# A tile's inputs in two parts, each with its own scale, semaphore and first-layer products

**Profile.** How to read it: one execution, slowest core, us unless ns; L and a number is a source line. 1 busy time by engine, 2 the same in 40 slices (tenths; PEclk the granted TensorE clock), 3 DMA queues, 4 the chain that set the end, 5 groups by cost and what they waited for, 6 DMA issues and landing times.

```text
span 716.0 us, 21639 instructions
## 1 busy us (share of the span) xinstructions
PE 646.4 (90%) x9452; PEld 582.4 (81%) x9452; DVE 474.7 (66%) x1370; ACT 306.7 (43%) x494; POOL 418.7 (58%) x437
## 2 busy tenths in 40 slices
PE   0059699997999999999999999999999999899998
PEld 0049599997999999999999999999999955454468
DVE  5879244757484765858496575749466788879670
ACT  0076455143534642553464345345433535434340
POOL 5777777777777777777777777777720003124100
PEclk9999799999999999999999999999999999999995
DMA  8963445544553535355335454646320376358400
GB/s 313 407 142 38 105 69 106 129 48 75 98 134 42 136 42 134 44 132 131 43 71 107 70 110 68 137 40 140 38 50 3 149 294 254 139 190 304 187 2 1
DMA packets 25630, 84.51 MB, mean 118 GB/s; under 512 B 9904, under 2 KB 10304, under 8 KB 21184
## 3 DMA queue, kind: packets, MB, share of 16 engines
q0 software_dynamic: 13312, 19.20, 24.5%
q1 hardware_dynamic: 12224, 63.94, 22.8%
HBM read 57.68 MB, written 25.42 MB: 116 GB/s over the span
## 4 chain that ended last, share of the span: by engine, by line
PE 79%; DVE 11%; POOL 3%; ACT 3%; issue 2%; DMA 1%; SPq 0%; DVEq 0%
PE acc L1133 18%; PE acc L1134 18%; PE acc L1135 18%; PE tp L1164 5%; PE yb L1209 4%; POOL nat L406 3%; PE tiny L1401 2%; DVE xT_sb L715 2%; PE tp L1133 2%; PE tp L1134 2%; PE tp L1135 2%; ACT xT_sb L439 2%; PE side L1172 1%; PE side L1171 1%; PE side L1140 1%
## 5 line engine op out<-in xcount | busy, mean ns | idle before, releaser
L406 POOL DMA_INDIRECT nat<-table,index x416 | 393.5, 946 | 131.1 <-issue 126.2
L1133 PE MATMUL acc<-xT_sb,arena 128*128 128x128 f16 x2304 | 405.4, 220 | 3.6 <-DVE xT_sb L715 3.6
L1134 PE MATMUL acc<-xT_sb,arena 128*128 128x128 f16 x2304 | 405.3, 220 | 0.0
L1135 PE MATMUL acc<-xT_sb,arena 128*128 128x128 f16 x2304 | 405.3, 220 | 0.0
L1133 PEld LDWEIGHTS acc<-xT_sb,arena 128*128 128x128 f16 x2304 | 228.1, 99 | 4.4 <-DVE arena L723 4.4
L1134 PEld LDWEIGHTS acc<-xT_sb,arena 128*128 128x128 f16 x2304 | 226.5, 98 | 1.5
L1135 PEld LDWEIGHTS acc<-xT_sb,arena 128*128 128x128 f16 x2304 | 226.4, 98 | 0.0
L451 ACT ACTIVATE arena<-acc,vec_sb,iv_h 128x128 f32<-128x128 f32 x128 | 57.7, 457 | 181.9 <-PE acc L1221 181.4
L785 DVE SCALAR_TENSOR_TENSOR yb<-spread,vec_sb,yb 128x256 f32<-128x256 f32 x304 | 126.8, 482 | 7.1 <-PE yb L1209 5.5
L414 POOL TENSOR_TENSOR arena<-arena 128x512 f16<-128x512 f32 x16 | 24.5, 1528 | 129.9 <-ACT arena L586 129.9
L439 ACT ACTIVATE xT_sb<-tp,sc_x 128x512 f16<-128x512 f32 (+1 forms) x77 | 49.6, 665 | 84.2 <-DVEq L708 59.7
(11 more groups left out here) (275 smaller groups left out, 880.0 us busy)
## 6 DMA issues: line engine op xcount, KB each, us to landing
x_spill<-nat SPq DMA_DIRECT2D x10, 1176.5 KB, 6.9
arena<-w1t SPq DMA_DIRECT2D x4, 2048.0 KB, 17.6
h_spill<-arena SPq DMA_DIRECT2D x16, 512.0 KB, 3.4
nat<-table,index POOLq DMA_INDIRECT x416
arena<-h_spill SPq DMA_DIRECT2D x3, 2048.0 KB, 8.4
xt_spill<-xT_sb SPq DMA_DIRECT2D x4, 1216.0 KB, 5.6
nat<-xt_spill SPq DMA_DIRECT2D x4, 1216.0 KB, 6.6
w_raw<-x_spill SPq DMA_DIRECT2D x4, 1176.5 KB, 5.8
```

The source lines that it names most:

```text
L406: nc.gpsimd.indirect_dma_start(nat[:, s, f * E:(f + 1) * E], None, table_rows, bass.IndirectOffsetOnAxis(ap=index[:, t, f:f + 1], axis=0), ...
L1133: mm(out, w(0), x(0), start=first, stop=False)
L1134: mm(out, w(0), x(1), start=False, stop=False)
L1135: return mm(out, w(1), x(0), start=False, stop=last)
```

**Starting point.**

| what | value |
|---|---|
| median of 3 runs | 716.42 us (715.09 to 719.2) |
| profiled execution, its own time | 717.76 us |
| its span in the profile | 716.0 us |
| PE busy | 646.4 us (90%) |
| DVE, ACT, POOL busy | 474.7, 306.7, 418.7 us |
| chain that ended last, PE's share | 79% |
| first product of the first layer | 50.85 us |
| gathers of tile 0 landed, turns begin | 41.57 us |

**Reference program.**

```python
emb = emb_tables[arange(26)[None, :], categorical_input]          # (2048, 26, 90)
x = concatenate([emb.reshape(B, -1), numerical_input], axis=1)    # (2048, 2353)
h = bn(relu(x @ w1.T + b1), g1, be1)                              # 1024
h = bn(relu(h @ w2.T + b2), g2, be2)                              # 512
h = h @ w3.T + b3                                                 # 256
xc = x
for i in range(3):
    s = xc @ cross_alphas[i]
    xc = xc * s[:, None] + cross_bias[i] + xc
z = bn(concatenate([xc, h], axis=1), bn_g, bn_b)
return sigmoid(z @ wf.T + bf)
```

**Patch.** The 5 groups of a tile are split into a first part (groups 0 and 1, 8 blocks, from the first 12 fields) and a second (groups 2 to 4, 11 blocks). Each part has its own gather semaphore, squares, total and scale, and its own products: TensorE runs all 8 blocks of outputs over the first part, then `between_parts`, then all 8 over the second. ScalarE moves the first part's sums out with the bias added (`first_part`), VectorE adds the second part's (`combine`), and ScalarE applies the relu afterwards, on four blocks at once. The turns of tile t + 1's first part stand among tile t's second-part products; those of its second part stand in its own `between_parts`. For tile 0, the first part is scaled and turned while the first layer's weights are still being looked through. The dots, the row numbers and the last sums take two scales per tile. The turns of y stand at other places, `EARLY` goes from 5 to 3, and the last tile's second part is evicted in three groups of blocks. The diff, cut:

```diff
+    PARTS = (range(0, 2), range(2, GROUPS))
+    KS = tuple(range(GK * part[0], min(KT, GK * (part[-1] + 1))) for part in PARTS)
+    FIELDS = -(-(KS[0][-1] + 1) * PT // E)
...
+        SUM_H_AT, ASK_AT = 26, 44
+        SHIFT2_AT = {20: 0, 24: 1, 28: 2, 32: 3}
+        DOTS_AT, SPREAD_AT, TURN_AT, SUM_X_AT = 14, 50, {58: 0, 60: 1}, 68
+        Y_AT, Y_AT_LAST = {2: 0, 12: 1, 36: 2}, {2: 0, 12: 1, 36: 2, 52: 3}
+        EARLY = 3
+        LAST_BLOCKS = [range(0, 3), range(3, 6), range(6, 8)]
...
-        def acc_bank(t, m):
-            if t == 0:
-                return acc[m // TB][:, (m % TB) * PT:(m % TB + 1) * PT]
-            return acc[m % 2][:, 0:PT]
-        def landed(t):
-            return 16 * NT * (t // SLOTS + 1)
+        def acc_bank(t, part, m):
+            if part and t == TILES - 1:
+                i = [m in some for some in LAST_BLOCKS].index(True)
+                return [*acc, yb[0]][i], m - LAST_BLOCKS[i][0]
+            return (yb if t == 0 and part else acc)[m // TB], m % TB
...
-                    ).then_inc(s_gath[s], 16)
+                    ).then_inc(s_gath[s][f >= FIELDS], 16)
...
-            def sum_squares(t):
+            def sum_squares(t, part):
                 s = t % SLOTS
-                act.wait_ge(s_gath[s], landed(t))
-                act.wait_ge(s_num[s], 16 * (t // SLOTS + 1))
-                twin = (KT - 1) * PT + TWIN
-                nc.scalar.copy(nat[:, s, twin:twin + LAST], nat[:, s, D - LAST:D])
-                nc.scalar.activation(squares[:, :], nat[:, s, 0:D], ACT.Square,
-                                     accum_out=mx_x[:, t % 2:t % 2 + 1]).then_inc(s_askx, 1)
+                act.wait_ge(s_gath[s][part], landed(t, part))
+                o = KS[0][-1] * PT + PT
+                cols = slice(o, D) if part else slice(0, o)
+                if part:
+                    act.wait_ge(s_num[s], 16 * (t // SLOTS + 1))
+                    twin = (KT - 1) * PT + TWIN
+                    nc.scalar.copy(nat[:, s, twin:twin + LAST], nat[:, s, D - LAST:D])
+                nc.scalar.activation(squares[:, cols], nat[:, s, cols], ACT.Square,
+                                     accum_out=mx_x[:, part, t % 2:t % 2 + 1]).then_inc(s_askx, 1)
...
-            def relu_h1(t, some):
-                p, j = place(t)
+                                     ACT.Copy, scale=sc_x[:, j, part:part + 1]).then_inc(s_hi, 1)
+            def first_part(t, some):
                 for m in some:
-                    act.wait_ge(s_acc, M1 * t + m + 1 if t else TB * (m // TB + 1))
+                    act.wait_ge(s_acc[0], M1 * t + TB * (m // TB + 1))
                     if m == 0 and t >= 2:
                         act.wait_ge(s_hlo, 2 * (t - 1))
-                    nc.scalar.activation(hf[t % 2][:, m, :], acc_bank(t, m), ACT.Relu,
-                                         bias=b1[:, m:m + 1], scale=iv_h[:, p, j:j + 1]).then_inc(s_h1, 1)
+                    bank, i = acc_bank(t, 0, m)
+                    nc.scalar.activation(hf[t % 2][:, m, :], bank[:, i * PT:(i + 1) * PT], ACT.Identity,
+                                         bias=b1[:, m:m + 1], scale=iv_h[:, t % 2, 0:1]).then_inc(s_pre, 1)
+            def relu_h1(t, i):
+                some = blocks_of(t)[i]
+                act.wait_ge(s_comb, 2 * t + i + 1)
+                h = hf[t % 2][:, some[0]:some[-1] + 1, :]
+                nc.scalar.activation(h, h, ACT.Relu).then_inc(s_h1, len(some))
...
+            act.wait_ge(s_wask, 1)
+            sum_squares(0, 0)
+            for g in PARTS[0]:
+                upper(0, g)
...
+            for k in range(5, 15):
                 upper_w1(k)
-            relu_h1(0, range(M1))
-            sum_squares(1)
-            for g in range(GROUPS):
+            sum_squares(1, 0)
+            for k in range(15, 17):
+                upper_w1(k)
+            for g in PARTS[0]:
                 upper(1, g)
-            for t in range(1, TILES):
+            act.wait_ge(s_w1l, KT - SHIFT + 1)
+            first_part(0, range(M1))
+            for k in range(17, KT):
+                upper_w1(k)
+            relu_h1(0, 0)
...
+            for t in range(1, TILES - 1):
+                relu_h1(t - 1, 1)
                 sum_squares_h(t - 1)
-                relu_h1(t, [0])
+                first_part(t, range(5))
                 upper_h(t - 1)
-                relu_h1(t, [1])
-                if t < TILES - 1:
-                    park_h(t - 1)
-                relu_h1(t, [2])
+                first_part(t, range(5, M1))
+                sum_squares(t, 1)
+                for g in PARTS[1]:
+                    upper(t, g)
+                park_h(t - 1)
                 if t % 2:
                     times_p(t - 1)
-                relu_h1(t, [3])
-                if t % 2:
                     times_p(t)
-                relu_h1(t, [4])
+                if t == SEEN1 + 2:
+                    root(1, M1)
+                relu_h1(t, 0)
                 if t % 2:
                     spread_rows(t // 2)
-                if t == SEEN1 + 1:
-                    root(1, M1)
-                if t < TILES - 1:
-                    sum_squares(t + 1)
-                    relu_h1(t, [5])
-                    for g in range(2):
-                        upper(t + 1, g)
-                    relu_h1(t, [6])
-                    for g in range(2, GROUPS):
-                        upper(t + 1, g)
-                    relu_h1(t, [7])
...
+            def combine(t, i):
+                some = blocks_of(t)[i]
+                q = slice(some[0], some[-1] + 1)
+                dve.wait_ge(s_pre, M1 * t + some[-1] + 1)
+                dve.wait_ge(s_acc[1], M1 * t + some[-1] + 1)
+                bank, i = acc_bank(t, 1, some[0])
+                n = len(some)
+                v.scalar_tensor_tensor(out=hf[t % 2][:, q, :],
+                                       in0=bank[:, i * PT:(i + n) * PT].rearrange("p (m r) -> p m r", m=n),
+                                       scalar=iv_h[:, t % 2, 1:2], in1=hf[t % 2][:, q, :],
+                                       op0=ALU.mult, op1=ALU.add).then_inc(s_comb, 1)
...
+                combine(t - 1, 1)
+                y_blocks([0])
+                h1_statistics(t - 1, range(M1))
+                y_blocks([1])
+                hidden_scale(t - 1)
+                if t == 3:
+                    second_scale()
+                if t == SEEN1 + 3:
+                    scale_w2()
+                y_blocks([2])
+                tile_scale(t, 1)
+                for i in PARTS[1]:
+                    lower(t, i)
                 if t % 2:
-                    if c >= 0:
-                        y_block(c, 5)
-                    hidden_scale(t - 1)
-                    if t == 3:
-                        second_scale()
                     row_numbers(t // 2)
-                    if c >= 0:
-                        y_block(c, 6)
-                    lower_h(t - 1)
-                    if c >= 0:
-                        for g in range(7, YBLOCKS):
-                            y_block(c, g)
-                    if t == SEEN1 + 1:
-                        ask_w2()
-                else:
-                    y_block(c, 0)
-                    hidden_scale(t - 1)
-                    y_block(c, 1)
-                    lower_h(t - 1)
-                    if t == SEEN1 + 2:
-                        scale_w2()
-                    for g in range(2, 5):
-                        y_block(c, g)
-                    if t == 2:
-                        second_weights()
-                h1_statistics(t, range(5))
-                tile_scale(t + 1)
-                for g in range(GROUPS):
-                    lower(t + 1, g)
+                lower_h(t - 1)
+                y_blocks([3, 4])
+                if t == 2:
+                    second_weights()
+                if t == SEEN1 + 2:
+                    ask_w2()
+                combine(t, 0)
+                tile_scale(t + 1, 0)
+                for i in PARTS[0]:
+                    lower(t + 1, i)
...
+            def between_parts(t):
+                dots(t, 0)
+                turn(t, 2)
+                turn(t, 3)
+                if t >= 2 and t < TILES - 1:
+                    turn_y(t // 2 - 1, 5 * (t % 2) + 3)
+                pe.wait_ge(s_hscale, t)
+                if t == 3:
+                    pe.wait_ge(s_h2s, 1)
+                if t == SEEN1 + 3:
+                    pe.wait_ge(s_w2s, 1)
+                sum_x(t, 1)
+                if t >= 2:
+                    turn_y(t // 2 - 1, 5 * (t % 2) + 4)
+                turn(t, 4)
...
+            for g in PARTS[0]:
                 turn(0, g)
-            total(s_askx, 1, SUM_X, mx_x[:, 0:1], s_sumx)
+            pe.wait_ge(s_alpha, 1)
+            sum_x(0, 0)
+            pe.wait_ge(s_scale, 1)
+            total(s_wask, 2, SUM_W, mx_w[:, :], s_wsum)
+            for g in range(2, GROUPS - 1):
+                turn(0, g)
...
+                    if k == 13:
```

(222 more changed lines are left out.)

156 lines of the change are left out of this document (81 added, 75 removed).

**Predicted.** TensorE was taken to bound the first layer. 66 us bare between parts, less 18 us of old waits and clock and 12 us at the start, plus 3 at the end, made +39; clock added 8 to 10: 762 us, range 738 to 786.

**Effect.** New time over old: 1.1802, so slower.

The changed kernel takes 847.62 us (846.27 to 848.51) against 716.91 us in the same comparison: ratio 1.1802, 95% interval 1.1778 to 1.1827. It is slower by 131 us; 46 us had been forecast. The profiled execution has a span of 844.5 us.

A forecast was written before the change was run, and what follows sets the result against it.

The forecast's parts named there:

- 4.4 us bare per tile, 66 us in all: Between a tile's two parts: TensorE lacks cover for 2.8 us plus 1.6 us, 4.4 us per tile, times 15.
- The second half: From the total of the second part's squares to the last group's turn: 2.8 us bare, one turn of y as cover.
- the first, sized 1.6: Wait for the second part's squares: ScalarE needs about 4.1 us against some 2.5 us of TensorE work, 1.6 us more.
- the clock costs 8 to 10 us, in half of the tiles: First layer: idle stretches over 3 us cost about 1.6 us of clock; paid by half the tiles, +8 to +10 us.
- 12 us come back at the start and 18 us of old waits and their clock: Tile 0 starts before 50.85 us, saving 12; 11.3 of turn waits, 5 of waits on y, 2 of clock save 18.
- the end costs 3 us: After the first layer: the shorter cover of the second layer's weights adds 3 us.
- The rival: Between the parts nothing is bare, start and old waits are saved: about 697 us; faster by over 0.5% given 0.09.
- The other rival: Set against the follow-up with the chain hidden: the split's evictions, sums and totals keep time above 810 us; no chance given.

**Why the prediction had the direction and missed the size.**

The prediction was 762 us, 46 us over the kernel before. Its mechanism, a chain bare between the parts of every tile, was right and nearly right in size; three other terms failed. The clock was put at 8 to 10 us and the busy time grew by 41; 30 us were to come back at the start and from old waits and about 8 did; the end was put at 3 us and cost 19.

**The main cause, shown.** The change takes a serial chain between engines (squares of the second part on ScalarE, their total on TensorE, the scale on VectorE, then rounding and lowering of a group) out of the shadow of first-layer products and puts it between the two parts, where TensorE has almost nothing else in its queue. TensorE is idle 2.40 us for the squares and 2.58 us for the lowered group in a typical tile, about 5 us in each of 15 tiles, and after these gaps it works for a while at 1.2 GHz instead of 2.4 (in tile 8 its products then start 0.107 us apart instead of 0.056). With that chain moved back among the first part's products, except for the turn of the last group, and the split itself kept, the kernel took 744.76 us instead of 847.62: 103 of the 131 us. The first layer became 101.3 us shorter by this repair: 69.1 us of idle time and 32.2 of busy time.

**Step: 4.4 us bare per tile, 66 us in all. Right, a little small.** It is 5.1 us on average, 76 us in all. The second half was sized 2.8 and is 2.58 in most even tiles; the first, sized 1.6, is 2.40: after the first part ScalarE has four evictions, the rounding of the hidden tile, a copy of 49 columns and the squares, which in tile 8 take from 384.44 to 388.40 us, while TensorE was through with its dots and turns at 386.15, 1.9 us after it began them, where 2.5 us had been put down. In odd tiles the total of the next tile's first part waits for its squares as well, 0.8 to 1.3 us, 6.3 us in all. The prediction had no such term.

**Step: the clock costs 8 to 10 us, in half of the tiles. The right mechanism, sized at a quarter.** The busy time of the first layer grew by 41.0 us. The two gaps come 0.8 us apart in a typical tile (0.4 to 1.1 in all), and the granted clock fell in every tile from 1 to 15, not in half of them. The size had been taken from a stretch with a single wait of 3.6 us in the trace before, 1.6 us of clock; by the prediction's own numbers half of 15 tiles would already be 12 us. With the gaps filled by products that nobody reads, the clock held at 1.00 in all tiles but three and the kernel took 820.52 us, 27 us less, though TensorE did more. 80.7 us of busy time in the first layer ran at half clock, and half of it is 40.3 us, nearly the 41.0 by which busy time grew (before the change it was 12.7 us, so the difference accounts for 34 of them by this count). The other 7 us would be work that the split adds, such as its additional totals; no run isolates them. The Trainium skill, page "TensorE: Matmul & The Clock Gate", section "HAM oscillation — how this bites in real kernels", tells of a kernel whose waits recur in every step, so that it starts each step cold, and counts throttled time times one half as the loss; the trace here agrees in kind.

**Not in the prediction: one-column products close together.** In tile 2 four groups of single-column products were moved from 10 steps apart to 4 (a step is a block of the first layer, three products). Tile 2, which had been at full clock, then had 17.1 us at half clock, and had it still when the gaps between the parts were gone, with TensorE busy 40.00 of 40 us in the trace. Spaced 14 steps apart, still without those gaps, they left tile 2 at full clock; two pairs of kernels differ by 5.4 and 5.6 us. That is part of the 41 us of busy time. The spacing also changed the groups' places in the tile, and no run separates the two.

**Step: 12 us come back at the start and 18 us of old waits and their clock. Wrong, about 8 us.** All 19.3 us of old idle time in the first layer went, but 4.0 us of waits for weights and the 6.3 us in odd tiles came, and the first product is 1.4 us later: 7.6 us are left. The first product starts at 52.3 us, not before 50.9. The scale of the weights comes later (TensorE's total of their maxima at 42.7 instead of 37.0 us) because VectorE now scales and lowers tile 0's first part between the maxima: it stands idle for 3.57 us until the total of that part's squares is there, so its fourth scan of the weights starts at 33.39 instead of 29.09 us, and the lowering takes another 1.40. ScalarE then squares tile 0's second part only behind two blocks of weights, and TensorE has the total of those squares (48.15 us), the last turn and the clearing of the banks (49.24 to 52.3 us) in front of its first product. The pause before tile 1, 6.7 us before the change, does go, but tile 0 has the 4.0 us of waits for weights in its place: tile 1 starts 2.4 us earlier than before. Even in the kernel with the chain moved back, new waits stand where the old ones were: its first layer is idle for 17.5 us, against 19.3 before.

**Step: the end costs 3 us. Right in direction, sized at a sixth, its cause in part open.** The stage after the first layer takes 18.8 us longer. Only three blocks of second-layer weights, not five, are ready to cover the sums of the last tile, and ScalarE scaled two tiles of x (2.2 us each) before the squares that TensorE waited for. TensorE's idle time in this stage grew from 4.1 to 17.4 us, with the clock at half for 38.3 instead of 22.7 us. With another order on ScalarE, on top of the chain moved back, the kernel took 741.73 us instead of 744.76, and TensorE was idle 2.4 us less in this stage. That the rest is the shorter cover, which was the prediction's reason, was not tried.

**The rival.** That ScalarE and VectorE would finish in the shadow of the dots and turns fell: the two waits are in the trace of every tile from 1 to 15. The other rival, that the split costs by itself (more evictions, totals and sums on VectorE), fell as the main cause when the chain was moved back: tiles 7 and 8 take 63.3 us there against 63.1 before. With the one-column products apart too, the first layer as a whole is within 1 us of before (523.5 against 522.8). That is a balance: TensorE is busy 2.9 us longer and idle 2.1 us less, and the busy time holds 5.9 us less of half clock, so by this count the split does add some 6 us of work.

The sum, measured against forecast: idle time in the first layer +67 us (forecast about +38), its busy time +41 (about +7, all by the clock), the end +19 (+3), the time up to the first product +1.

**What to carry to other kernels.**

When work is cut into parts that each need a number from a chain across engines, ask for every part what the busiest engine has in its queue between asking for that number and needing it; the chain keeps its 3.4 us from the total to the turn, only its cover changes. Price a gap on TensorE that recurs in every tile with the clock as well: here 5.0 us of idle time in a tile came with 2.4 to 2.9 us more of slow products (the even tiles 6, 8, 12 and 14 took 38.3 to 38.8 us, and 30.9 without the gaps). An early start is worth only what the next serial steps let through, so follow the first product back through all that stands ahead of it.

**What the runs showed of the hardware that was not expected.**

- Two gaps of 2.40 and 2.58 us with some 0.8 us of work between them (0.4 to 1.1) took the clock to 1.2 GHz in each tile; in the kernel that keeps only the gap of 2.6 us, it did so in some tiles (tile 8) and not in others (tile 6), with 61.4 us at half clock in the first layer against 109.2.
- The clock fell without any idle time in the trace too: at 40.00 of 40 us busy it was granted at 0.79 where groups of one-column products stood 4 steps apart, and at 1.00 where they stood 14 apart and at other places in the tile. The row of the kernel with the chain moved back and the groups 4 steps apart:

```profile
120.00:160.00 40.00, 40.00 (x499) 39.93 (x497) 22.37 (x63) 10.14 (x21) 30.25 (x33) 0.79 0.47 82
```

- Useless products in two waits per tile made a kernel faster by 27 us, though the stretch between the parts still took 8.0 us, against 8.3 with the waits idle.
